# Epsilon added by VectorE instead of GpSimd, another order of the frames' roots and turns before q, and filler products in four attention gaps

## What was changed

- A column with epsilon stands beside each tile of squares, so that VectorE's sum contains it; GpSimd's addition for the groups is gone. For the tokens' norms VectorE adds epsilon in an instruction of its own behind the aggregation.
- At the tail's end the frames' work has another order. The second batch's root comes before the last group's; the last batch is turned and projected ahead of the turn of batch 0; copies of the turned tokens stand later, batch 0's in two parts on VectorE, and batch 1's second part is made by ScalarE.
- Filler: 25 products fewer around the end of the tail (45 to 20 calls of `keep_clock`'s product), and 3, 2, 2 and 3 more in attention steps 5, 6, 7 and 7.
- The last experts' product waits for gated units in two halves; its outputs are added two tiles at a time (three additions for six).

```diff
         ("k", 1, 1, 7), ("k", 2, 1, 6), ("v", 0, 1, 7), ("v", 1, 1, 4)]
 OUT_STEP = {4: 0, 5: 1, 6: 2, 8: 3, 9: 4, 10: 5}
 PADS = 3
+CLOCK_AT = {5: 3, 6: 2, 7: 2}
 VALUES = [(0, 0), (0, 1), (0, 2), (0, 3), (0, 4), (0, 5), (1, 2), (1, 3), (1, 0), (1, 1), (1, 4), (1, 5)]
...
@@ -116,6 +117,7 @@
 
 BATCHES = ((0, 4), (4, 5), (5, 6))
 PROJ_RSTD, LN1_RSTD = (1, 2, 5), (3, 4, 6)
+YTA = len(BATCHES) + 1
...
-        neg_half, eps = sb("neg_half", [P, CHUNK]), sb("eps", [P, 4])
+        neg_half = sb("neg_half", [P, CHUNK])
...
-        sq = sb("sq", [P, 2, 512])
+        sq = sb("sq", [P, 2, 4 * (P + 1)])
         var = sb("var", [P, 2, 4])
-        vare = sb("vare", [P, 2, 4])
...
+        def squares(g):
+
+            return sq[:, g.par, 0:g.tiles * (P + 1)].rearrange("p (t c) -> p t c", c=P + 1)
...
             a, b = ((3, 0), (1, 2))[k - 1]
             return ps[:, a, 0:P], ps[0:E - P, b, 0:P]
 
-        def by_clip(k, copy, buf, turned):
-
-            for h in (0, 1) if k == 0 else (slice(0, 2),):
-                last = copy(buf.rearrange("p (par q h j) -> p j h q par", par=2, h=2, j=NF)[:, BATCHES[k][0]:BATCHES[k][1], h],
-                            turned.rearrange("p (j h q par) -> p j h q par", h=2, par=2, q=CLIPS // 2)[:, :, h])
-            return last
+        def by_clip(k, h, copy, buf, turned):
+
+            return copy(buf.rearrange("p (par q h j) -> p j h q par", par=2, h=2, j=NF)[:, BATCHES[k][0]:BATCHES[k][1], h],
+                        turned.rearrange("p (j h q par) -> p j h q par", h=2, par=2, q=CLIPS // 2)[:, :, h])
 
         def attn_out():
...
             sp.dma_start(gate_rows.rearrange("p e t -> p (e t)"),
                          gate_table.rearrange("e f t -> (e f t)").unsqueeze(0).to_broadcast([P, EXPERTS * TOK])).then_inc(gates_in, 16)
             for k in range(NF // 2):
-                sp.wait_ge(acc_done, NF + 2 * (k + 1))
+                sp.wait_ge(acc_done, NF + k + 1)
                 sp.dma_start(out.rearrange("(f p) e -> p f e", p=FT)[:, 2 * k:2 * k + 2, :],
                              acc[:, 2 * k:2 * k + 2, :]).then_inc(stored, 16)
...
                 while turned_to <= max(g.fed):
                     turn_group(every[turned_to - BEFORE_TAIL + 2])
                     turned_to += 1
-                if g.n == GROUPS - 2:
-                    project(0)
-                if g.n >= GROUPS - 2:
-                    keep_clock(4, 7)
+                if g.n == GROUPS - 1:
+                    keep_clock(2, 7)
                 if g.n == FOLD_AT + 4:
                     pe.wait_ge(fold_scaled, 2)
...
                 if g.n == GROUPS - 3:
                     turn_frames(0)
                 if g.n == GROUPS - 2:
+                    project(0)
                     turn_group(every[turned_to - BEFORE_TAIL + 2])
                     turned_to += 1
-                    keep_clock(8, 7)
                     turn_frames(1)
                     project(1)
-                    keep_clock(4, 7)
+                    keep_clock(2, 7)
                 while turned_to <= g.n - 2:
                     turn_group(every[turned_to - BEFORE_TAIL + 2])
                     turned_to += 1
             keep_clock(10, 7)
             turn_group(TAIL[-1])
-            turn_tokens1(0)
             turn_frames(2)
             project(2)
+            keep_clock(6, 7)
+            turn_tokens1(0)
             turn_tokens1(1)
-            keep_clock(15, 7)
             turn_tokens1(2)
 
...
 
 
             pe.wait_ge(att_in, ATT_LOADS * 16)
-            pe.wait_ge(yTa_ready, len(BATCHES))
+            pe.wait_ge(yTa_ready, YTA)
...
                     turn_scores(step_a - 2)
+                if step_a == NT - 1:
+                    pe.wait_ge(h2_ready, OUT_STEP[NT - 2] + 1)
+                    keep_clock(3, 6)
                 if step_a in OUT_STEP:
...
                 if 0 <= step_a - 2 < NT:
                     values(step_a - 2)
+                if step_a in CLOCK_AT:
+                    keep_clock(CLOCK_AT[step_a], 4)
                 if step_a == NT:
...
                     pe.wait_ge(h2_ready, NF)
-                else:
+                elif d < len(DOWN) - 1:
                     pe.wait_ge(gated, 2 * sum(len(experts(j)) for j in range(chunks[0] + 1)))
                 opens, closes = d < 2, d == 0 or d == len(DOWN) - 1
                 for f in range(NF):
+                    if d == len(DOWN) - 1 and f in (0, NF // 2):
+                        pe.wait_ge(gated, 2 * sum(len(experts(j)) for j in range(chunks[0])) + (1 if f == 0 else 2) * len(experts(chunks[0])))
                     if d == 1 and f % 2 == 0:
                         pe.wait_ge(acc_done, f + 2)
...
             output(NF - 1)
-            pe.wait_ge(yTa_ready, len(BATCHES) + 1)
...
                 act.wait_ge(conv_done, g.n + 1)
                 wait(act, var_done, g.n - 1)
-                nc.scalar.activation(sq[:, g.par, 0:g.tiles * P], prod[g.bank][:, 0:g.tiles * P], ACT.Square,
+                nc.scalar.activation(squares(g)[:, :, 0:P], prod[g.bank][:, 0:g.tiles * P].rearrange("p (t c) -> p t c", c=P), ACT.Square,
                                      scale=P ** -0.5).then_inc(sq_done, 1)
...
             for k in range(len(BATCHES)):
                 act.wait_ge(ln1_turned, k + 1)
-                by_clip(k, lambda o, i: nc.scalar.activation(o, i, ACT.Copy), yT_a, turned_tokens(k)[0]).then_inc(yTa_ready, 1)
+                copy = lambda o, i: nc.scalar.activation(o, i, ACT.Copy)
+                for h in (0, 1) if k == 0 else (slice(0, 2),):
+                    last = by_clip(k, h, copy, yT_a, turned_tokens(k)[0])
+                last.then_inc(yTa_ready, 1)
+            by_clip(1, slice(0, 2), copy, yT_b[0:E - P, :], turned_tokens(1)[1]).then_inc(yTa_ready, 1)
 
...
             def rstd_group(g):
                 pool.wait_ge(var_done, g.n + 1)
                 t = g.tiles
-                pool.tensor_tensor(vare[:, g.par, 0:t], var[:, g.par, 0:t], eps[:, 0:t], ALU.add).then_inc(rstd_step, 1)
-                pool.wait_ge(rstd_step, g.n + 1)
                 wait(pool, norm_done, g.n - 1)
-                pool.tensor_tensor(rstd[:, g.par, 0:t], vare[:, g.par, 0:t], neg_half[:, 0:t], ALU.pow).then_inc(rstd_done, 1)
+                pool.tensor_tensor(rstd[:, g.par, 0:t], var[:, g.par, 0:t], neg_half[:, 0:t], ALU.pow).then_inc(rstd_done, 1)
 
             def step(i, s, last):
...
             pool.memset(ones[:, :], 1.0).then_inc(ones_made, 1)
             pool.memset(neg_half[:, :], -0.5).then_inc(consts, 1)
-            pool.memset(eps[:, :], EPS).then_inc(consts, 1)
+            pool.memset(sq.rearrange("p two (t c) -> p (two t) c", c=P + 1)[:, :, P:], EPS).then_inc(consts, 1)
             pool.memset(early.rearrange("p (g c) -> p g c", c=QUAD * P)[:, RING0 // QUAD - 2:, (QUAD - 1) * P:], 0.0).then_inc(consts, 1)
             pool.memset(x1[:, (RING1 - 1) * P:RING1 * P], 0.0).then_inc(consts, 1)
...
                 pool.wait_ge(high_made, j + 1)
                 k, w = piece(j, HIGH_PIECES)
                 pool.tensor_tensor(gu_low[k][:, w], gu_raw[k][0][:, w], gu_high[k][:, w], ALU.subtract).then_inc(low_made, 1)
-            def rstd_tokens(k, sem_in, at, rows, a, b):
-
-                pool.wait_ge(sem_in, at)
-                pool.tensor_scalar(vtok[0:rows, a:b], mv[0:rows, a:b, 1], 1.0, EPS, ALU.mult, ALU.add).then_inc(tok_var, 1)
+            def rstd_tokens(k, a, b):
+
                 pool.wait_ge(tok_var, k)
-                pool.tensor_tensor(rtok[0:rows, a:b], vtok[0:rows, a:b], neg_half[0:rows, a:b], ALU.pow).then_inc(tok_rstd, 1)
+                pool.tensor_tensor(rtok[:, a:b], vtok[:, a:b], neg_half[:, a:b], ALU.pow).then_inc(tok_rstd, 1)
 
             def rstd_frames(k):
 
-                rstd_tokens(PROJ_RSTD[k], frame_stats, 2 * k + 2, P, *BATCHES[k])
+                rstd_tokens(PROJ_RSTD[k], *BATCHES[k])
 
             def rstd_frames1(k):
 
-                rstd_tokens(LN1_RSTD[k], ln1_stats, 2 * k + 2, P, *BATCHES[k])
+                rstd_tokens(LN1_RSTD[k], *BATCHES[k])
             for g in [group(ITERS - 1, NS - 1)] + TAIL:
+                if g.n == GROUPS - 1:
+                    rstd_frames(1)
                 rstd_group(g)
                 if 0 <= g.n - LOW_AT < 2 * HIGH_PIECES:
                     low_piece(g.n - LOW_AT)
                 if g.n == GROUPS - 3:
                     rstd_frames(0)
-                if g.n == GROUPS - 2:
-                    rstd_frames(1)
-                    rstd_frames1(0)
+            rstd_frames1(0)
             rstd_frames1(1)
             rstd_frames(2)
...
 
             for a in range(NT):
                 if a == NT - 2:
-                    rstd_tokens(LN2_RSTD + 1, ln_stats, 2, P, *LN2_TILES[0])
+                    rstd_tokens(LN2_RSTD + 1, *LN2_TILES[0])
                 pool.wait_ge(rsum_done, a + 1)
                 pool.tensor_tensor(att_own[:, a % 4], att_own[:, a % 4],
```

(64 more changed lines are left out.)

## The program it belongs to

```python
h = x[:, None, :]                                  # x: 64 x 4000
for w, g, b, s in zip(conv_ws, ln_gs, ln_bs, (5, 2, 2, 2, 2, 2, 2)):   # widths 10, 3, 3, 3, 3, 2, 2
    h = conv1d(h, w, s)                            # 128 channels
    h = gelu(layernorm_over_channels(h, g, b, eps=1e-5))
h = layernorm(h) @ proj_w + proj_b                 # 768 tokens x 192
h = h + attention(layernorm(h))                    # 12 heads of 16, over the 12 tokens of a clip
h = h + moe(layernorm(h))                          # router of 8 experts, top 2, and a shared expert of 768
```

## The kernel as it stood

| | before |
|---|---|
| time, median of 3 | 529.93 us |
| time of the profiled execution | 528.83 us |
| its span in the trace | 527.0 us |
| PE busy | 509.4 us (97%) |
| PEld busy | 491.7 us (93%) |
| DVE busy | 316.1 us (60%) |
| ACT busy | 273.8 us (52%) |
| POOL busy | 277.8 us (53%) |
| L1242 POOL, epsilon | 27.4 us, 107 times |
| L1245 POOL, power | 104.6 us, 107 times |

### One profiled run, no edit

How to read it: one execution, slowest core, us unless ns; L and a number is a source line. 1 busy time by engine, 2 the same in 40 slices (tenths; PEclk the granted TensorE clock), 3 DMA queues, 4 the chain that set the end, 5 groups by cost and what they waited for, 6 DMA issues and landing times.

```text
span 527.0 us, 11975 instructions
## 1 busy us (share of the span) xinstructions
PE 509.4 (97%) x4251; PEld 491.7 (93%) x4251; DVE 316.1 (60%) x725; ACT 273.8 (52%) x440; POOL 277.8 (53%) x352
## 2 busy tenths in 40 slices
PE   8999999999999999999999999889999899999997
PEld 7899999999999999999999999779898799999996
DVE  4577777777777777777784455856256765122222
ACT  1566767676767676767674457653245552012111
POOL 3565858585858585858533379755412400145434
PEclk7999999999999999999999999999999899999999
DMA  6400000000000000000007100001500000600001
GB/s 157 118 2 1 1 2 0 0 0 0 0 0 0 0 0 0 0 0 0 0 2 299 61 2 2 0 2 39 187 2 4 1 2 3 240 1 0 1 0 46
DMA packets 6496, 15.47 MB, mean 29 GB/s; under 512 B 1424, under 2 KB 5311, under 8 KB 5696
## 3 DMA queue, kind: packets, MB, share of 16 engines
q1 hardware_dynamic: 6464, 15.03, 8.4%
HBM read 13.82 MB, written 1.20 MB: 29 GB/s over the span
## 4 chain that ended last, share of the span: by engine, by line
PE 80%; ACT 6%; DVE 5%; issue 5%; POOL 2%; SPq 1%; DMA 0%; POOLq 0%; DVEq 0%; ACTq 0%
PE ps L676 26%; PE ps L1014 6%; PE ps L727 6%; PE ps L684 4%; PE ps L686 4%; PE ps L685 4%; PE ps L658 4%; ACT early L1078 3%; PE ps L620 2%; PE ps L993 2%; PE ps L994 2%; PE ps L997 2%; PE ps L995 2%; PE ps L996 2%; PE ps L650 2%
## 5 line engine op out<-in xcount | busy, mean ns | idle before, releaser
L1062 ACT ACTIVATE sq<-ps 128x512 f32<-128x512 f32 (+3 forms) x107 | 60.1, 562 | 114.9 <-PE ps L686 81.6
L1245 POOL TENSOR_TENSOR rstd<-vare,neg_half 128x4 f32<-128x4 f32 (+3 forms) x107 | 104.6, 978 | 9.7 <-POOL vare L1242 2.6
L676 PE MATMUL ps<-shared,x 128*128 128x128 f32 (+1 forms) x696 | 104.5, 298 | 0.4 <-ACT x L1069 0.4
L676 PEld LDWEIGHTS ps<-shared,x 128*128 128x128 f32 x696 | 93.6, 191 | 4.0 <-ACT x L1069 0.6
L676 PE MATMUL ps<-shared,early 128*128 128x128 f32 x672 | 89.5, 275 | 0.9 <-ACT early L1069 0.7
L1242 POOL TENSOR_TENSOR vare<-var,eps 128x4 f32<-128x4 f32 (+3 forms) x107 | 27.4, 256 | 116.3 <-DVE var L1391 116.3
L1391 DVE TENSOR_REDUCE var<-sq 128x4 f32<-128x512 f32 (+3 forms) x107 | 67.7, 633 | 34.4 <-ACT sq L1062 34.1
L676 PEld LDWEIGHTS ps<-shared,early 128*128 128x128 f32 x672 | 82.9, 192 | 1.5 <-ACT early L1069 0.9
L1237 POOL TENSOR_TENSOR rstd<-vare,neg_half 128x10 f32<-128x10 f32 x40 | 78.1, 1954 | 6.7 <-DVE vare L1364 5.4
L1398 DVE TENSOR_TENSOR yn<-ps,rstd 128x512 f32<-128x512 f32 (+3 forms) x107 | 68.2, 638 | 9.3 <-POOL rstd L1245 9.1
L1069 ACT ACTIVATE x<-ps,col 128x512 f32<-128x512 f32 (+3 forms) x96 | 71.3, 743 | 4.1 <-PE ps L727 4.1
(11 more groups left out here) (217 smaller groups left out, 961.0 us busy)
## 6 DMA issues: line engine op xcount, KB each, us to landing
x<-gate_table SPq DMA_DIRECT2D x1, 3072.0 KB, 11.3
shared<-in_down SPq DMA_DIRECT2D x1, 1728.0 KB, 7.8
wg_a<-in_gate SPq DMA_DIRECT2D x1, 1152.0 KB, 5.0
wg_b<-in_gate SPq DMA_DIRECT2D x1, 1152.0 KB, 7.4
wu_a<-in_up SPq DMA_DIRECT2D x1, 1152.0 KB, 9.7
wu_b<-in_up SPq DMA_DIRECT2D x1, 1152.0 KB, 12.0
shared<-in_x SPq DMA_DIRECT2D x2, 450.0 KB, 7.0
shared<-in_conv_w SPq DMA_DIRECT2D x1, 640.0 KB, 8.6
```

Of the source, the lines that this page charges most:

```text
L676: return nc.tensor.matmul(prod[g.bank][:, P * t:P * (t + wide)], src[:, P * frame:P * frame + P], cw[:, base + block:base + block + wide, ...
L1245: pool.tensor_tensor(rstd[:, g.par, 0:t], vare[:, g.par, 0:t], neg_half[:, 0:t], ALU.pow).then_inc(rstd_done, 1)
```

## Timing with the edit

Faster: a run takes 0.51% less time than it did.

The changed kernel takes 525.97 us (median of 20 runs) where the kernel before takes 529.86 us (20 runs beside them): 3.9 us less. The ratio is 0.9949, with an interval of 0.9932 to 0.9966. The profiled execution took 525.68 us and its span is 523.9 us.

The account below looks back on a forecast made before the run. Chains of small instructions were taken to set the time where the change acts, TensorE the convolutions' loop; 1.2 + 1.9 + 1.1 + 0.4 = 4.6 us off 529.93 gives 525.3 us, range 522.8 to 528.2.

Parts of the forecast that it names:

- four gains: Convolutions' tail 1.2 us, way to q 1.9, attention's second half 1.1 and the end 0.4; sum 4.6 us.
- Epsilon: Convolutions' tail: additions of 0.20 us plus some 0.07 us handover lie on a few late groups' and attention steps' path; 1.2 us.
- In the loop: Convolutions' loop: TensorE is busy 99% of the time, so GpSimd's 107 epsilon additions are mostly off the path.
- The way to q: Before q: turns and copies moved out of the last batch's way, and a shorter wait behind fillers; 1.9 us.
- The step that failed: Before q: eight turns of batch 0, about 0.9 us, and VectorE's copies, 0.95 us, lie on the last batch's path.
- a shorter wait behind fillers: Way to q: TensorE turns the last group behind 20 fillers; a shorter wait is named within the 1.9 us.
- Attention: Attention's second half, clock 0.52 and 0.63 at 414 to 418 us: 1.1 us counted, since VectorE also paces the steps.
- the 1.7 us which half clock costs TensorE: Attention, 414 to 418 us: TensorE is busy throughout, so full clock would save up to 1.7 us.
- The end: Kernel's end: the 0.29 us wait goes, and paired additions and the earlier start save a little more; 0.4 us.
- The paired additions and the earlier stores: Kernel's end: paired additions and the earlier start save a little beyond the 0.29 us wait, within 0.4 us.
- The other side: Over q and k: 25 fewer fillers let clock halve, products some 4 us longer, about 531.8 us; slower has chance 0.05.

## Afterwards

### Why the prediction was right, and which of its terms were not

The forecast was 525.3 us out of four gains, 4.6 us in sum; measured were 525.97 us and 3.9 us. Its direction and its four places are right. But the gain on the way to q came by another cause than the one it was counted from, epsilon's size was met by luck, and a part of the end brought nothing.

**The main cause.** No single part makes the 3.9 us. By marks in the traces, the work that leads from the last convolution groups to q ends 1.8 us earlier (1.25 us of it by the new order with fewer fillers, products whose result nobody reads, and there by the fewer fillers above all; 0.54 us by epsilon), attention is 1.0 us shorter because its clock no longer falls, epsilon brings 0.7 us more before 332 us, and the end is 0.58 us shorter; 0.19 us are lost at the experts' start. Each was undone or done alone: with order and tail fillers as before, runs of like clock took 525.9 us instead of 524.85; without the attention fillers the kernel took 527.32 us instead of 525.97; with the old end 526.66 us; with epsilon alone, in runs that by clock and time kept full clock in attention, 526.35 us against 527.69 and 527.84.

**Epsilon: counted 1.2 us, measured 1.28, by luck, since it was not where it was put.** The prediction said that the additions of 0.20 us and their handover lie on the path of late groups and attention steps. With epsilon alone 0.74 us were gained before 332 us, of which 0.43 us ahead of a turn near 46 us, and 0.54 us from there to q. Attention gained nothing: with the same 3.4 us at half clock it took 47.38 us with the additions and 47.40 without, at full clock 46.12 us with them and 46.36 without. In the loop the change brought nothing between 46 and 319 us, as said. And in the tail near 333 us, where the addition took far more than 0.20 us, taking it out brought nothing either. The timeline before, and then after:

```profile
333.17 1.36 DVE L1530 TENSOR_TENSOR wg_b_r<-wg_b,x_r 64x1152 fp32r<-64x1152 f32 x1
333.22 1.37 POOL L1242 TENSOR_TENSOR vare<-var,eps 128x4 f32<-128x4 f32 x1 [0.62 <-DVE var L1391]
...
334.56 0.69 DVE L1398 TENSOR_TENSOR yn<-ps,rstd 128x512 f32<-128x512 f32 x1
334.67 1.01 POOL L1245 TENSOR_TENSOR rstd<-vare,neg_half 128x4 f32<-128x4 f32 x1
```

```profile
333.29 1.36 DVE L1538 TENSOR_TENSOR wg_b_r<-wg_b,x_r 64x1152 fp32r<-64x1152 f32 x1
333.33 2.17 POOL L1255 TENSOR_TENSOR rstd<-var,neg_half 128x4 f32<-128x4 f32 x1 [0.89 <-DVE var L1399]
...
334.67 0.69 DVE L1406 TENSOR_TENSOR yn<-ps,rstd 128x512 f32<-128x512 f32 x1
```

A GpSimd instruction that starts inside VectorE's subtraction of 1.36 us ends only after it; now the power is the one that is held up, 2.17 us instead of 1.01, and ends 0.30 us earlier, counted from the turn at 332 us, rather than 1.37. Even that is not passed on. VectorE's scaling (L1398, L1406) belongs to the group before and starts when VectorE's own subtraction ends; the scaling that needs this power starts at 337.17 us before and at 337.30 us after, behind one more such subtraction, when the power has been done since 335.68 and 335.50 us. The group turns started at 335.31 and 337.92 us before and at 335.42 and 338.05 us after. The Trainium skill, GPSIMD Engine Reference, section 1 (Specifications), says that GpSimd's access to SBUF is shared with VectorE and contended by VectorE instructions with two SBUF inputs; this subtraction has two, and the trace agrees. Where nothing holds it up the addition takes 0.19 or 0.20 us for one column as for four.

**The way to q: counted 1.9 us, measured 1.25, for another reason, and 0.36 of that is lost again.** The step that failed took the eight turns of the first batch's tokens (0.9 us) and VectorE's copies of them (0.95 us) for the last batch's path and counted both in full. The turns are worth about 0.13 us there: with the old filler counts the last batch's frames were turned 34.94 us behind the turn at 332 us in the new order, 35.07 us in the old one, since GELU, 0.46 us, ran beside the turns. The copies are worth nothing: from that batch's statistics to its scaling it is 1.52 us before and 1.50 us after, as GpSimd's root, for which the scaling waits too, was ready within 0.1 us of the copies. What made the gain are the fewer fillers ahead of the last groups: with the old counts the last group was turned at 34.12 us in the new order and at 34.08 us in the old one, with the new counts at 32.66 us. A copy that ScalarE now makes last before q gives 0.2 us back: from the last turn to q it is 1.19 us after and 1.00 us before. The 0.36 us are a later first product at 433 us, for which VectorE started a multiplication late; why it did is open, since its inputs and instructions there are the same.

**Fewer fillers before q were counted at nothing; they make the gain there.** The prediction named a shorter wait behind fillers and added no time for it. With the new order but the old 45 fillers the kernel took 531.16 us, slower than before, and q began 4.2 us later than after: 1.45 us by the fillers ahead of the last groups, and 2.8 us by a block of 15 ahead of the last turn. In the old order that block ran in a wait; in the new one it lands in front of work that is ready. Whether fewer fillers in the old order would have brought the same was not run.

**Attention: counted 1.1 us, measured 1.0.** That full clock would save less than the 1.7 us which half clock costs TensorE is right. The granted clock had been 0.52 and 0.63 for 4 us after 2 us in which TensorE was busy 1.29 us; with the fillers it was 1.00, and TensorE busy 1.94 us and more of each 2 us from 410 to 414 us. What the fillers do was shown twice: without them in the changed kernel the clock fell (0.53 and 0.61) and the stretch from q to the experts took 47.40 us instead of 46.36; alone on the kernel before they gave 46.12 us instead of 47.38. The clock's two levels are 1.2 and 2.4 GHz; the Trainium skill, TensorE: Matmul & The Clock Gate, "What's actually happening", says that a block sets them by how busy TensorE has been recently. By that, the gaps ahead of the fall are what costs, and these traces agree. With epsilon alone the half clock lasted 6.8 us instead of 3.4 in the profiled execution, which lengthened attention to 48.47 us: after a gain in one stage, 1.1 us were lost in the next. Why the fall came earlier and lasted longer there is open.

**The end: counted 0.4 us, measured 0.58, all of it by the wait.** The last two blocks of products took 4.63 us with the wait of 0.29 us between them and take 4.06 us in one block, 0.57 us less. That is more than the wait, since a product lasts 0.33 us and one that follows without a break starts before the one ahead of it has ended. The paired additions and the earlier stores, which the prediction counted too, show nothing: from the end of the last product to the end of the span it is 3.07 us before and 3.06 us after.

**The other side.** A fall of the clock over q and k, for 531.8 us, was named as the strongest way to a slower time. In the profiled execution the clock stayed at full there, though TensorE was busy only 1.14 and 1.18 of 2 us at 368 to 372 us. But of 20 runs, two took 531.53 and 531.54 us at a mean clock of 0.990 and one 528.24 us at 0.996; by clock and time, the clock fell in these at a place where it costs time. The two lie at the time that was named, but no such run was profiled, so where it fell is open.

### What to carry to other kernels

Filler products belong to the order of work around them: they are free only in waits, so whoever shortens a chain has to count them again, and whoever fills gaps gains only in executions where the clock would have fallen. An instruction that is taken out of a chain brings its length only where its engine is last: if it was itself held up by another engine, the next instruction is held up in its place, and if another engine is ready at nearly the same moment, as GpSimd's root beside VectorE's copies here, nothing is gained. So look what else ends just before each wait of the chain. When gains of about a microsecond are compared, lay traces beside each other by marks between stages, because where the clock is granted at the start moves everything behind it.

### What the runs showed of the hardware that was not expected

- In the first 15 us of the kernel before, half clock listed for 6.8 us went with an earlier start, not a later one: ahead of it the products ran at full speed. The kernel after lists no half clock there, but its eight products by `gram` near 6 us took 1.78 us where those of before took 1.05. The clock that a profile lists for the first microseconds is thus no measure of the speed there; the length of like products is.
- With epsilon alone the fall of the clock in the profiled execution began at 412 us instead of 414 us and lasted 6.8 us instead of 3.4, with the same instructions of TensorE in attention. By clock and time five of ten runs were of this kind, and two of 46 of the kernel before.
